# Reordering the three engines around the split scores of a product-key layer

### Which function is being tuned?

```python
x_norm = x * inv * norm_w
q = (x_norm @ wq).reshape(B, T, HEADS, 2, DIM_KEY)
sim = jnp.einsum('bthpd,hkpd->pbthk', q, keys)
s1, i1 = jax.lax.top_k(sim[0], K)          # HEADS = 8, K = 16, 32 keys a half
s2, i2 = jax.lax.top_k(sim[1], K)
all_scores = (s1[..., :, None] + s2[..., None, :])...
final_scores, pk = jax.lax.top_k(all_scores, K)
hidden = jnp.einsum('btd,bthkd->bthk', x_norm, wd)   # wd, wu: chosen rows of 1024 experts
hidden = gelu(hidden) * relu(final_scores)
out = jnp.einsum('bthk,bthkd->btd', hidden, wu)
```

### What was edited?

Operations change places on three engines. On ScalarE the Gelu table load goes ahead of the mid part of tile 0; the read of the split goes ahead of tile 1's scores, and the read of pairs(2) ahead of tile 0's Gelu. On VectorE both halves of tile 0 are searched before the residual of tile 1. On TensorE the score product of tile 1 goes behind the turn of tile 0's split, and pairs(2) ahead of hidden_units(0, 1). Eight more filler products (`keep_warm`) run after the first subtraction of tile 0; no other operation is added or dropped.

```diff
--- before.py
+++ after.py
@@ -742,21 +742,21 @@
                    stop=True).then_inc(sim_mm, 1)
             attend(1, 1)
             less(0, sim_hm[:, 0, :, 0, :], sim_hi_ready, rest_mm)
-            keep_warm(8, spare_sum)
+            keep_warm(16, spare_sum)
+            turn_xn(0)
             turn_xs(1, 1)
-            turn_xn(0)
             less(0, sim_hm[:, 0, :, 1, :], mid_ready, low_mm)
             keep_warm(4, spare_sum)
+            hidden_units(0, 0)
+            turn_split(0)
             pe.wait_ge(xsT_ready, T + 2)
             mm(second_sim, xsT[:, 1, P:2 * P], w_sim[:], start=True, stop=True).then_inc(sim_mm, 1)
-            hidden_units(0, 0)
-            turn_split(0)
+            pe.wait_ge(pick_const, 3)
+            pe.wait_ge(up_in, 16)
+            pairs(2)
             hidden_units(0, 1)
             less(1, sim_hm[:, 1, :, 0, :], sim_hi_ready, rest_mm)
-            pe.wait_ge(pick_const, 3)
-            pe.wait_ge(up_in, 16)
             turn_xn(1)
-            pairs(2)
             pairs(3)
             hidden_units(1, 0)
             less(1, sim_hm[:, 1, :, 1, :], mid_ready, low_mm)
@@ -1001,18 +1001,18 @@
 
             scores_of(0)
             high_of(0)
+            load_table(ACT.Gelu)
             mid_of(0)
+            normalised(0)
             turned_xs(1, 1)
-            normalised(0)
-            load_table(ACT.Gelu)
             low_of(0)
             slack_of(0)
+            read_split(0)
             scores_of(1)
             high_of(1)
-            read_split(0)
+            read_pairs(2)
             hidden_units(0)
             normalised(1)
-            read_pairs(2)
             mid_of(1)
             low_of(1)
             read_pairs(3)
@@ -1396,9 +1396,9 @@
 
 
             best_halves(0, 0)
+            best_halves(0, 1)
             residual(1, 1, xs)
             residual_sum(2, 1)
-            best_halves(0, 1)
             best_half(0)
             mean_square_of_tile(1)
             tails(0, 0)
```

### What did one profiled run look like?

One profiled execution on the slowest core, in us unless ns is written; L12 is line 12 of the kernel. 1 busy time (PEld: TensorE's weight loads), 2 busy tenths in 40 slices (PEclk: granted clock), 3 DMA queues, 4 the chain that ended last, 5 costly groups with the idle time before them and its releaser, 6 DMA issues.

```text
span 76.5 us, 1957 instructions; the slowest of 8 cores (75.8 to 76.5 us)
## 1 busy us (share of the span) xinstructions
PE 67.0 (88%) x531; PEld 54.9 (72%) x531; DVE 59.5 (78%) x278; ACT 42.5 (56%) x80; POOL 34.6 (45%) x50
## 2 busy tenths in 40 slices
PE   1998999989896988998699899979999878999970
PEld 1987778878695976477558667627947767999960
DVE  1373366888887887664789979999999889999930
ACT  0704356699579835536699997959989170000000
POOL 4525600015000003201878999599999999200000
DMA  0756799996000000000000000000000000000001
GB/s 0 207 133 158 227 239 185 354 312 183 4 4 0 0 0 9 0 0 4 0 0 0 4 9 4 0 0 0 0 0 0 0 9 0 0 4 0 18 16 34
DMA packets 5408, 4.05 MB, mean 53 GB/s; under 512 B 277, under 2 KB 5014, under 8 KB 5398
## 3 DMA queue, kind: packets, MB, share of 16 engines
q1 hardware_dynamic: 5110, 3.80, 18.0%
q10 hardware_dynamic: 288, 0.13, 0.6%
HBM read 3.80 MB, written 0.13 MB: 51 GB/s over the span
## 4 chain that ended last, share of the span: by engine, by line
PE 37%; issue 16%; DVE 14%; POOL 12%; ACT 10%; DMA 6%; DVEq 1%; ACTq 1%; POOLq 0%
PE work L709 8%; DMA w_in<-in_L_xattn_WQ 6%; POOL weight L378 6%; POOL weight L398 4%; PE summed L723 3%; PE ring L723 3%; DVE top L1314 2%; DVE hh L1229 2%; ACT sim_hm L802 2%; ACT sim L802 2%; DVE gw L1387 2%; PE summed L431 2%; ACT splitT L802 1%; PE ring L649 1%; POOL cand L362 1%
## 5 line engine op out<-in xcount | busy, mean ns | idle before, releaser
L378 POOL TENSOR_TENSOR weight<-sim 128x1024 f32<-128x1024 f32 (+1 forms) x8 | 13.4, 1697 | 0.0
L329 POOL TENSOR_TENSOR rstd<-var_eps,mhalf 128x1 f32<-128x1 f32 x4 | 2.3, 572 | 16.5 <-DVE var_eps L1086 12.8
L709 PE MATMUL summed<-ident,weight 128*128 128x128 f32 x64 | 7.8, 273 | 0.5 <-POOL weight L398 0.5
L431 PE MATMUL summed<-warm_in 128*128 128x128 bf16 x63 | 6.8, 278 | 1.6 <-DVE warm_in L1042 1.6
L709 PEld LDWEIGHTS summed<-ident,weight 128*128 128x128 f32 x64 | 7.1, 141 | 1.3 <-issue 0.9
L709 PE MATMUL work<-ident,weight 128*128 128x128 f32 x64 | 7.3, 273 | 0.1
L431 PEld LDWEIGHTS summed<-warm_in 128*128 128x128 bf16 x63 | 6.0, 130 | 1.9 <-issue 1.6
L709 PEld LDWEIGHTS work<-ident,weight 128*128 128x128 f32 x64 | 7.0, 141 | 0.3 <-issue 0.3
L398 POOL TENSOR_TENSOR weight<-weight,mask 128x1024 uint32<-128x1024 uint32 x3 | 7.1, 2364 | 0.0
L1378 DVE SCALAR_TENSOR_TENSOR weight<-ring,theta,weight 128x1024 f32<-128x1024 f32 x5 | 6.3, 1279 | 0.2 <-ACT weight L802 0.2
L806 ACT ACT_TABLE_LOAD x4 | 5.1, 1283 | 2.2 <-DVE warm_in L1042 2.1
(11 more groups left out here) (227 smaller groups left out, 168.9 us busy)
## 6 DMA issues: line engine op xcount, KB each, us to landing
wq_in<-in_L_ffn_wq SPq DMA_DIRECT2D x2, 512.0 KB, 8.9
down_in<-in_L_ffn_expert_down SPq DMA_DIRECT2D x1, 512.0 KB, 10.9
up<-in_L_ffn_expert_up SPq DMA_DIRECT2D x1, 512.0 KB, 11.4
ffn_in<-in_L_ffn_w_gate SPq DMA_DIRECT2D x1, 256.0 KB, 5.2
ffn_in<-in_L_ffn_w_up SPq DMA_DIRECT2D x1, 256.0 KB, 6.8
ffn_in<-in_L_ffn_w_down SPq DMA_DIRECT2D x1, 256.0 KB, 5.3
keys_in<-in_L_ffn_keys SPq DMA_DIRECT2D x1, 256.0 KB, 6.4
xin<-in_x SPq DMA_DIRECT2D x1, 128.0 KB, 2.8
```

Of the source, the lines that this page charges most:

```text
L329: tt(rstd[:, t:t + 1], var_eps[:, t:t + 1], mhalf[:, t:t + 1], ALU.pow).then_inc(rstd_ready, 1)
L378: return tt(weight[:, u, a * NK:b * NK].rearrange("p (i j) -> p i j", j=NK), half[:, 0, a:b].unsqueeze(2).broadcast_to([P, b - a, NK]), ha ...
L431: mm(to, warm_in[:], warm_in[:], start=True, stop=True, skip_group_check=True)
L709: last = mm(sums[t][:, c, :], weight[:, u, c * P:(c + 1) * P], ident[:], start=(at == 0 and c % 4 == 0), stop=(at == HEADS - 1 and c % 4 = ...
```

### What were the times without the change?

| | |
|---|---|
| time, median of 3 | 77.72 us (77.52 to 78.15) |
| the profiled execution | 78.01 us, slowest core's span 76.5 us, other cores 75.8 to 76.1 us |
| granted TensorE clock | 1.0 of full speed as the mean of every core |
| TensorE busy | 67.0 us (88%) |
| VectorE busy | 59.5 us (78%) |
| ScalarE busy | 42.5 us (56%) |
| GpSimd busy | 34.6 us (45%) |

### Did it help?

The kernel now needs 0.95% more time.

The changed kernel takes 78.53 us (median of 6), against 77.78 us for the kernel before on the same chips: a ratio of 1.0095, 95% interval 1.0079 to 1.0111. It is 0.75 us slower, a loss clear of noise and just under 1%. One of the six executions took 84.64 us, with the four cores of one die at mean granted clocks of 0.84 to 0.92; the ratio leaves it out.

What follows compares the result with a forecast made beforehand. ScalarE, TensorE and VectorE feed each other head by head, VectorE almost without a gap, so a late select moves the end about as far. Sum: 77.7 - 0.1 + 1.2 = 78.8 us, range 77.6 to 79.4.

Steps and rivals of the forecast that it cites:

- What it moves first is worth little: Tile 0's start: split turned about 0.13 us earlier, select(2) at 45.6 against 45.73; VectorE's own search of tile 0 gains nothing.
- The table load holds the mid part: ScalarE, tile 0: the table load ends about 1.7 us earlier, but mid_of(0) waits behind it, from 38.14 to about 38.93.
- hidden_units(0, 1) behind pairs(2) pushes pairs(3), the Gelu and xnT: TensorE: hidden_units(0, 1), 1.1 us, runs behind pairs(2); pairs(3) falls to about 45.6, Gelu ends 46.4, tile 1's xnT 46.6.
- The low part of tile 1 falls ahead of the read of pairs(3): ScalarE: low part 46.40 to about 48.15, read of pairs(3) 46.68 to 48.4, select(3) 48.83 to 49.6; select(4) to select(7) 1.2 late.
- The sum of 1.1 us: Whole kernel: 0.1 us won at select(2), 1.2 us lost at select(4) to select(7) and all of tile 1's search.

### Why was the prediction right on the time and wrong on part of the cause?

**The outcome and its main cause.** The kernel became 0.75 us slower (77.78 to 78.53 us, ratio 1.0095). The main cause is that work which had filled the waits of ScalarE and TensorE was moved behind them. Two moves do it. The turn of tile 0's split and its copy to SBUF were put ahead of tile 1's score product, score copy and high copy, which had filled TensorE's wait for the low part and ScalarE's wait for the turned split; and pairs(2) and its read were put ahead of hidden_units(0, 1), tile 0's Gelu and the xnT copy, which had run while splitT was copied and pairs(2) formed. Either move alone, made in the kernel before, lengthens the stretch from VectorE's first search of tile 0 to the last y, 37.47 us, by more than the whole change does: by 1.24 us for the split alone (79.26 us against 77.79 us, ratio 1.0181) and by 1.14 us for pairs(2) alone. The whole change costs 0.81 us of that stretch. Putting pairs(2) and its read back in the changed kernel recovers nothing (38.40 against 38.28 us), so either move is enough for a loss of this size; the changed kernel with only the split put back was not run. In the changed kernel ScalarE stands idle for 0.97 us before the splitT copy, 0.50 us before the read of pairs(2) and 1.31 us before tile 1's low part, where the kernel before had no listed wait at the first two places and 0.56 us at the third. Therefore the read of pairs(4) starts 13.35 us after the first search and not 11.76 us, and select(4) waits for it.

**"What it moves first is worth little": right on the whole.** I expected select(2) 0.13 us earlier, because the split would be turned sooner with tile 1's score product out of the way, and nothing from VectorE. It came 0.25 us earlier. By itself the move of the score product turned the split no sooner: the splitT copy started 5.41 us after the first search with that move alone, as in the kernel before. In the changed kernel, where the early table load also brings the low part forward, it started after 5.08 us. The other part I missed is the reordered search: putting both halves of tile 0 ahead of the residual brings tile 0's threshold 0.12 us earlier, at 8.47 to 8.49 us after the first search in the kernels that have the reordering and 8.58 to 8.60 us in those that have not. Its instructions are the same; probably fewer of them follow directly on one they depend on, which no run separated.

**The table load holds the mid part: right, and it does no harm.** The mid part started 38.66 - 36.45 = 2.21 us after the first search and not 38.14 - 36.73 = 1.41 us, 0.8 us later as forecast. Putting the load back made the stretch 0.78 us longer, since the early load covers a wait of 0.62 us that ScalarE otherwise has for the first subtraction. That loss also holds 0.41 us in which ScalarE waits for turn_xn(0) behind the filler products. The load took 1.28 us; it started 0.02 us after the operation before it had ended (37.23 to 37.25 us), and the next one started 0.02 us after it. The Trainium skill, "ScalarE: Activation LUTs", section "What ACT_TABLE_LOAD costs", gives the same 1283 ns for the load and adds about 1380 ns of drain for each switch. The trace agrees with the first and shows no such drain on either side of the load; the measurement decides.

**hidden_units(0, 1) behind pairs(2) pushes pairs(3), the Gelu and xnT: the step that failed.** The times forecast were near for xnT of tile 1 (done at 46.6 us; measured 46.12 us, or 46.40 us with the 0.28 us by which this core reached the first search sooner) and 0.5 us too late for pairs(3) (45.6 us; measured 45.05 us counted so). But the time of hidden_units(0, 1) on TensorE was not what held them last. With three of its four products left out, every select and the last y stayed within 0.01 us, and TensorE's wait for xnT grew from 0.57 to 1.24 us. Tile 0's Gelu waits for ScalarE itself, which reads pairs(2) first. TensorE is only just behind: hidden_units(0, 1) ended 0.13 us before the Gelu started, so the two orders hold it almost together. The move of tile 1's score product, which I counted only as 0.93 us in TensorE's time, costs 1.24 us when it is made alone, together with the split's earlier place: the product then ends after the turned split is ready, tile 1's two copies come later, by 1.9 us, and TensorE's subtraction of tile 1 and pairs(2) wait behind them.

**The low part of tile 1 falls ahead of the read of pairs(3): right, with its size.** select(3) was forecast 0.8 us late and is 0.64 us late, select(4) to select(7) were forecast 1.2 us late, and of them select(4) and select(7) are 1.27 us late. Part of that match is luck: I had the read of pairs(4) 1.8 us late, with 0.6 us to spare; it came 1.59 us late, and of the 0.49 us between its end and select(4) 0.17 us was left, so 0.32 us was used up. With the read of pairs(3) put ahead of the low part the kernel took 78.23 us, against 77.79 us for the kernel before there, and the stretch fell by 0.31 us: select(3) is then on time, but select(4) is held by the late Gelu all the same. That ScalarE idled for 1.31 us with the read of pairs(3) ready behind it fits what the Trainium skill says in "PSUM — Partial Sum Buffer", section "Engine vs sequencer instructions", that ScalarE's queue is strict first in, first out. The trace agrees: the sums of pairs(3) were complete at 45.79 us and their read started at 47.99 us, behind the low part at 47.71 us.

**The sum of 1.1 us: too large by the slack behind the selects.** I let the whole delay of the selects reach the end. (The sum also takes off 0.1 us for the early select(2), which has no place beside a delay that was already counted against the kernel before.) Of the 1.27 us at select(7), 1.03 us are left at tile 1's threshold and 0.83 us at weigh(0, 0), and 0.81 us at the last y. In the kernel before, VectorE waited for GpSimd's chain at both places. GpSimd's rows there, on core 4:

```profile
58.01 0.64 POOL L371 TENSOR_TENSOR cand<-tail,top 128x256 f32<-128x256 f32 x1
58.60 2.38 POOL L398 TENSOR_TENSOR weight<-weight,mask 128x1024 uint32<-128x1024 uint32 x1
```

VectorE's rows on the same core, where tile 1's second round begins:

```profile
58.47 0.21 DVE L1344 MATCH_REPLACE8 cand<-first,cand 128x62 f32<-128x62 f32 x1
58.85 0.06 DVE L1056 MEMSET carrier<- 128x1 f32 x1 [0.18 <-DVE cand L1344]
58.85 0.91 DVE L1353 MAX8 second<-cand 128x8 f32<-128x94 f32 x5
```

and the same place in the changed kernel:

```profile
59.86 0.21 DVE L1344 MATCH_REPLACE8 cand<-first,cand 128x62 f32<-128x62 f32 x1
59.99 0.26 DVE L1353 MAX8 second<-cand 128x8 f32<-128x94 f32 x1
```

The second round's first half needs the replacements of the first four heads, which were done earlier, and GpSimd's tail candidates. After the change it starts 0.13 us behind the start of the last replacement; before, it was 0.38 us. The profile puts that wait down to VectorE itself, but VectorE's own part costs nothing after the change, so I read it as the tail candidates, which ended at 58.65 us. This is 0.25 us of slack. The masked product ended at 60.98 us, TensorE had waited 0.56 us for it, and its sum ended at 62.18 us, just ahead of weigh(0, 0) at 62.29 us, which starts 1.40 us after select(15) and only 1.20 us after it in the changed kernel: another 0.20 us. The change delayed the two GpSimd operations by only 0.08 and 0.07 us against the first search, so these waits took up 0.44 us. In the chain of waits of the kernel before, GpSimd has 12% of the span; in that of the changed kernel it has no share. This slack accounts for the difference between 1.1 us forecast and 0.75 us measured. It also decides on which side of 1% the time ends: I gave 0.62 to slower by over 1%, and the time ended 0.95% slower, with 1% inside the interval.

**What stays open.** The two moves together with the load and the reordered search cost less (0.81 us) than either alone, so their costs cannot be added. Each of the two moves changed the order on TensorE and on ScalarE at once; no run changed one engine's order alone. How much of the 0.78 us of the table load is its place and how much the fillers ahead of turn_xn(0) was not separated.

### What carries over to other kernels?

When an engine works through its list in order, look at what stands in its waits before moving an urgent operation forward: an operation put ahead wins only if what it waits for is ready then, otherwise the work that filled the wait moves behind it. Look at every engine that the move touches. Here, with only the split moved ahead, its copy to SBUF did not start earlier at all, the first of the two copies it overtook came 1.9 us later, and TensorE stood idle for 0.87 us where tile 1's score product had been. Before adding up a delay to the end, ask of each later wait which engine it is for; one that belongs to another chain is slack, and it took 0.44 us of 1.27 us here.

### What did the runs show of the hardware?

Each order of the same instructions gave a stretch of 37 to 39 us, from the first search of tile 0 to the last y, that agreed between the eight cores of a profile within 0.05 us, while the spans of the changed kernel's cores differed by 0.7 us (76.3 to 77.0 us). In four of the six experiments' profiles a single core had a mean granted clock of 0.978 and a span 1.2 to 2.4 us longer than the next. With the split alone moved ahead in the kernel before, it was core 0 at 78.4 us. Its stretches of the trace, and below them one of core 2 of the same profile (start and end in us, length, busy time of TensorE's matmuls and weight loads, VectorE, ScalarE and GpSimd, granted clock, DMA share and rate):

```profile
9.00:12.00 3.00, 2.25 (x14) 1.69 (x14) 1.54 (x5) 1.19 (x6) 0.00 (x0) 0.98 1.03 207
12.00:15.00 3.00, 2.99 (x14) 3.00 (x15) 2.42 (x9) 1.43 (x6) 0.00 (x0) 0.50 0.87 258
15.00:18.00 3.00, 3.00 (x31) 2.99 (x31) 2.20 (x13) 1.96 (x4) 0.85 (x2) 0.95 1.04 294
20.00:36.00 16.00, 13.84 (x117) 11.20 (x117) 12.48 (x44) 10.20 (x21) 1.21 (x2) 1.00 0.01 2
```

```profile
9.00:12.00 3.00, 2.88 (x21) 2.38 (x21) 1.66 (x6) 1.53 (x7) 0.00 (x0) 1.00 1.01 201
```

From 12 to 15 us core 0 was granted half the clock, the level of 1.2 GHz, after three microseconds in which its TensorE had been busy for 2.25 us; core 2, busy for 2.88 us there, kept 1.00. At the lower level core 0 ran 14 matmuls in the 3 us, and 31 in the next three with the clock nearly full. From 20 to 36 us it had 1.00 again. The loss was over before the changed part began, so the stretch of that core, 38.70 us, agreed with the others', and a cause could be read there even on the chip where the times of the kernel before ran from 77.93 to 79.62 us.
